# One audio tower: the group schedule of the middle stage, from 43 slots to 34 slots that wrap into the next group

**Trace summary.** One profiled execution on the slowest core, in us unless ns is written; L12 is line 12 of the kernel. 1 busy time (PEld: TensorE's weight loads), 2 busy tenths in 40 slices (PEclk: granted clock), 3 DMA queues, 4 the chain that ended last, 5 costly groups with the idle time before them and its releaser, 6 DMA issues. The chain is left out here.

```text
span 3465.5 us, 55683 instructions
## 1 busy us (share of the span) xinstructions
PE 2876.9 (83%) x15156; PEld 2417.7 (70%) x15156; DVE 2354.1 (68%) x7723; ACT 1876.6 (54%) x3526; POOL 1221.7 (35%) x1042
## 2 busy tenths in 40 slices
PE   7998788888888888888888888888888854998885
PEld 5886577777777777777777777777777743777664
DVE  3221677777777777777777777777777734776774
ACT  2110556565655565556556555665565533766664
POOL 0000232233332232323322223232222332888887
PEclk9998899999999999999999999999999967999998
DMA  5331310000000000000000000000000006998986
GB/s 164 112 125 61 134 44 15 14 16 15 16 17 22 15 15 14 16 16 16 16 22 15 14 14 17 15 16 19 19 15 14 14 15 201 220 216 207 210 206 120
DMA packets 138668, 212.53 MB, mean 61 GB/s; under 512 B 42720, under 2 KB 106720, under 8 KB 128352
## 3 DMA queue, kind: packets, MB, share of 16 engines
q1 hardware_dynamic: 71984, 175.26, 15.7%
q0 software_dynamic: 64896, 35.24, 7.7%
q10 hardware_dynamic: 1584, 0.15, 0.0%
HBM read 145.23 MB, written 64.87 MB: 61 GB/s over the span
## 5 line engine op out<-in xcount | busy, mean ns | idle before, releaser
L1093 POOL TENSOR_TENSOR g_lo<-g_raw,g_hi 128x444 fp32r<-128x444 f32 x256 | 288.7, 1128 | 991.9 <-ACT g_hi L874 991.9
L790 PE MATMUL bank<-ident,a 111*111 111x111 f32 (+3 forms) x2048 | 322.4, 280 | 323.1 <-ACT a L851 318.2
L851 ACT ACTIVATE a<-bank,ntau 111x221 f32<-111x221 f32 (+1 forms) x1024 | 399.5, 443 | 339.7 <-DVE ntau L1013 336.8
L790 PEld LDWEIGHTS bank<-ident,a 111*111 111x111 f32 (+3 forms) x2048 | 230.7, 157 | 455.8 <-ACT a L851 397.7
L1530 POOL DMA_INDIRECT out_T<-yrow,ids x280 | 452.1, 1615 | 152.2 <-issue 82.7
L804 PE MATMUL bank<-at_full,v_full 111*128 111x222 f32 (+1 forms) x2048 | 496.4, 366 | 0.0
L753 PE MATMUL bank<-k_full,q_only 128*111 128x222 f32 (+1 forms) x2048 | 488.3, 362 | 1.9 <-ACT a L851 1.9
L997 DVE MAX8 cand<-bank 111x8 f32<-111x221 f32 (+1 forms) x1024 | 353.1, 386 | 188.3 <-PE bank L753 179.9
L753 PEld LDWEIGHTS bank<-k_full,q_only 128*111 128x111 f32 (+1 forms) x2048 | 361.1, 181 | 65.0 <-issue 17.3
L878 ACT ACTIVATE at_full<-bank 111x442 f32<-111x442 f32 x512 | 272.5, 532 | 222.7 <-PE bank L790 221.9
L1000 DVE MATCH_REPLACE8 z_rest<-cand,bank 111x221 f32<-111x221 f32 (+1 forms) x1024 | 379.7, 379 | 0.0
(11 more groups left out here) (213 smaller groups left out, 6056.9 us busy)
## 6 DMA issues: line engine op xcount, KB each, us to landing
wb<-wblk SPq DMA_DIRECT2D x70, 1024.0 KB
raw<-in_xT SPq DMA_DIRECT2D x32, 792.0 KB, 5.7
xr<-bins SPq DMA_DIRECT2D x70, 288.0 KB, 3.5
wblk<-wpack SPq DMA_DIRECT2D x9, 1024.0 KB, 4.8
h_scratch<-stage SPq DMA_DIRECT2D x8, 888.0 KB, 5.0
h_next<-h_scratch SPq DMA_DIRECT2D x32, 222.0 KB, 6.4
h_res<-h_scratch SPq DMA_DIRECT2D x32, 222.0 KB, 5.2
out_T<-brow SPq DMA_DIRECT2D x32, 222.0 KB
```

The lines of the kernel that those rows point to most:

```text
L790: last = nc.tensor.transpose(at[0:NI[jc], jc * TP + c * IC:jc * TP + c * IC + NI[c]], a[u % 2][0:NI[c], c, jc * IC:jc * IC + NI[jc]], iden ...
L851: last = nc.scalar.activation(a[u % 2][0:NI[c], c, 0:T], z[u % 2][0:NI[c], c * TP:c * TP + T], ACT.Relu, bias=ntau[0:NI[c], u, c:c + 1])
L1093: nc.gpsimd.tensor_tensor(g_lo[d % 2][:], g_raw[d % 2][:], g_hi[d % 2][:].bitcast(F32), ALU.subtract).then_inc(g_lo_done, 1)
```

**Starting point.**

- median of 3 runs: 3465.8 us (3459.92 to 3471.63)
- the profiled execution: time, span: 3467.36 us, 3465.5 us
- mean granted TensorE clock: 0.946
- busy: TensorE, VectorE: 2876.9 us (83%), 2354.1 us (68%)
- busy: ScalarE, GpSimd: 1876.6 us (54%), 1221.7 us (35%)

**Reference program.**

```python
# h: (64, 221, 128) tokens, 3 patch embeddings concatenated
h = h + _L0_attn_ref(_layernorm(h), W_qkv, W_out, b_out)
h = h + _L0_ffn_ref(_layernorm(h), ...)

def _L0_attn_ref(x, W_qkv, W_out, b_out):        # 8 heads of 64
    qkv = x @ W_qkv
    q, k, v = to_heads of the three parts
    sim = einsum('bhid,bhjd->bhij', q, k) * 64 ** -0.5
    attn = sparsemax(sim)                        # max(sim - tau, 0), tau from the sorted row
    out = einsum('bhij,bhjd->bhid', attn, v)
    return out @ W_out + b_out

def _L0_ffn_ref(x, ...):                         # 2 shared experts, 8 routed, top 2
    shared = sum of 2 experts: gelu(x @ sw1 + sb1) @ sw2 + sb2
    probs = softmax(x @ gate_w.T + gate_b); top_v, top_i = top_k(probs, 2)
    routed = sum over the 2 chosen: top_v * (gelu(x @ rw1 + rb1) @ rw2 + rb2)
    return shared + routed
```

**Patch.** The list has 34 slots. Units start every two slots, scores at slot 2u; the transposes of unit u stand in slot 2u + 4, behind the scores of unit u + 2, and its values in slot 2u + 5. Those of unit 15 fall into slots 0 and 1 of the following body, and so do the attention's output (slot 2) and the second layer norm (slots 3, 5 and 7), which are now part f of that body and use the shared banks. The value projections of heads 4 to 7 move to slots 2 to 8 of their own group. The shared experts' up products are given slots by a table, with the down product three slots behind. In a slot, TensorE does scores, transposes, up, down, shared products and values in this order, and ScalarE does the relu before the gelu.

```diff
-SLOTS = 43
+SLOTS = 34
 SBLOCKS = NSH * FB
-UP_EVERY, DN_AFTER = 4, 3
+DN_AFTER = 3
...
 def scores_at(s):
-    return unit_at(s, -1) if s > 3 else {0: 1, 2: 2}.get(s)
-
-
-SCORES0_AT, ATTENTION0_AT = 38, 40
+    return unit_at(s, 0)
 
 
 def attention_at(s):
 
 
 def transposes_at(s):
-    return unit_at(s, 2)
+    return unit_at(s, 4) if s else UNITS - 1
 
 
 def values_at(s):
-    return unit_at(s, 4) if s > 5 else 0 if s == 5 else None
-
-
-OUT_AT, OVER_AT = 35, 32
+    return unit_at(s, 5) if s != 1 else UNITS - 1
+
+
+OUT_AT, OVER_AT = 2, 31
...
-SHARED = {1: [("logits", 0, "f")], 3: [("xrow", 0, "f")], 9: [("prefix", 0, "f")], 33: [("base", 0, "f")],
-          5: [("q", 2, "h")], 6: [("k", 2, "h")], 14: [("q", 3, "h")], 16: [("k", 3, "h")],
-          10: [("mean", 0, "n")], 12: [("var", 0, "n")], 18: [("spread", 0, "n")],
-          20: [("v", (0, 0, 0), "n")], 22: [("q", 0, "n")], 24: [("v", (0, 1, 0), "n")],
-          25: [("k", 0, "n")], 26: [("v", (1, 0, 0), "n")], 28: [("v", (1, 1, 0), "n")],
-          30: [("q", 1, "n")], 32: [("k", 1, "n")],
-          34: [("v", (0, 0, 1), "n")], 36: [("mean2", 0, "h")], 37: [("v", (0, 1, 1), "n")],
-          40: [("v", (1, 0, 1), "n")], 42: [("v", (1, 1, 1), "n")]}
-EXP_AT, SOFTMAX_AT, TOP2_AT, IDS_AT = 4, 4, 5, 6
-COMBINE_AT = 32
+SHARED = {2: [("v", (0, 0, 1), "h")], 3: [("mean2", 0, "f")], 4: [("v", (0, 1, 1), "h")], 5: [("var2", 0, "f")],
+          6: [("v", (1, 0, 1), "h")], 7: [("spread2", 0, "f")], 8: [("v", (1, 1, 1), "h")], 9: [("logits", 0, "f")],
+          10: [("q", 2, "h")], 11: [("xrow", 0, "f")], 12: [("k", 2, "h")], 13: [("mean", 0, "n")],
+          15: [("prefix", 0, "f"), ("q", 3, "h")], 16: [("k", 3, "h")], 17: [("var", 0, "n")], 19: [("spread", 0, "n")],
+          21: [("v", (0, 0, 0), "n")], 22: [("v", (0, 1, 0), "n")], 24: [("q", 0, "n")],
+          25: [("v", (1, 0, 0), "n")], 26: [("k", 0, "n")], 28: [("v", (1, 1, 0), "n")],
+          31: [("q", 1, "n")], 32: [("k", 1, "n")], 33: [("base", 0, "f")]}
+UP_AT = {9: 0, 11: 1, 14: 2, 16: 3, 19: 4, 21: 5, 24: 6, 26: 7}
+EXP_AT, SOFTMAX_AT, TOP2_AT, IDS_AT = 10, 11, 13, 12
+COMBINE_AT = 31
 
 
 def scatter_at(s):
-    return (s - 12) // 3 if s % 3 == 0 and 12 <= s < 36 else None
-
-
-SQUARE1_AT, SQUARE2_AT = 11, 37
-
-LN2 = {38: "var", 40: "spread"}
+    return (s - 17) // 2 if s % 2 and 17 <= s < 33 else None
+
+
+SQUARE1_AT, SQUARE2_AT = 14, 4
...
+            def unit_count(body, u, more):
+
+                return body.at(u + more - (UNITS if u == UNITS - 1 else 0), h=UNITS)
+
+            def unit_part(body, u):
+
+                return u is not None and (body.f if u == UNITS - 1 else body.h)
...
+            def pe_transposes(pe, body, u):
+
+                wait(pe, at_full_done, unit_count(body, u, 0))
+                pe.wait_ge(relu_done, unit_count(body, u, 1))
...
             def pe_body(pe, body):
                 for s in range(SLOTS):
-                    d = up_at(s)
-                    if body.f and d is not None:
...
                     if body.h and scores_at(s) is not None:
                         pe_scores(pe, body, scores_at(s), this_group(body))
-                    if body.n and s == SCORES0_AT:
-                        pe_scores(pe, body, 0, next_group(body))
-                    d = dn_at(s)
-                    if body.f and d is not None:
...
-                    u = transposes_at(s)
-                    if body.h and u is not None:
-                        wait(pe, at_full_done, body.at(u, h=UNITS))
-                        pe.wait_ge(relu_done, body.at(u + 1, h=UNITS))
...
-                    u = values_at(s)
-                    if body.h and u is not None:
...
-                    if body.h and s in LN2:
-                        what = LN2[s]
-                        if what == "var":
-                            pe.wait_ge(ln2_sq, body.at(1, h=1))
-                        else:
-                            pe.wait_ge(ln2_rs, body.at(1, h=1))
-                        ln_product(pe, z[1], what, h2).then_inc(ln2_pe, 1)
+                    if unit_part(body, transposes_at(s)):
+                        pe_transposes(pe, body, transposes_at(s))
+                    if body.f and up_at(s) is not None:
+                        pe_up(pe, body, up_at(s))
+                    if body.f and dn_at(s) is not None:
+                        pe_dn(pe, body, dn_at(s))
                     for k, _, what, arg in uses(body, s):
                         pe_shared(pe, body, k, what, arg)
+                    if unit_part(body, values_at(s)):
+                        pe_values(pe, body, values_at(s))
...
             def act_body(act, body):
                 for s in range(SLOTS):
...
+                    if body.h and attention_at(s) is not None:
+                        act_attention(act, attention_at(s), this_group(body))
                     d = up_at(s)
                     if body.f and d is not None:
                         wait(act, g_lo_done, body.at(d - 1, f=SBLOCKS))
                     if body.f and s == EXP_AT:
                         act.wait_ge(lg_done, body.at(1, f=1))
                         nc.scalar.activation(ex[:], lg[:], ACT.Exp).then_inc(ex_done, 1)
-                    if body.h and attention_at(s):
-                        act_attention(act, attention_at(s), this_group(body))
-                    if body.n and s == ATTENTION0_AT:
-                        act_attention(act, 0, next_group(body))
                     if body.f and d is not None:
                         act.wait_ge(gelu_done, body.at(d + 1, f=SBLOCKS))
                         nc.scalar.activation(g_hi[d % 2][:], g_raw[d % 2][:], ACT.Copy).then_inc(g_hi_done, 1)
                     u = transposes_at(s)
-                    if body.h and u is not None:
-                        act.wait_ge(at_done, body.at(u + 1, h=UNITS))
+                    if unit_part(body, u):
+                        act.wait_ge(at_done, unit_count(body, u, 1))
...
+                elif what == "spread2":
+                    dve.wait_ge(sh_done, done)
+                    nc.vector.tensor_tensor(x2f[:], xc[:], sh[:, 0:NT], ALU.mult).then_inc(free, 1)
+                    dve.drain()
+                    nc.vector.tensor_copy(x2_hi[:], x2f[:])
+                    dve.drain()
+                    nc.vector.tensor_tensor(x2_lo[:], x2f[:], x2_hi[:].bitcast(F32), ALU.subtract).then_inc(x2_done, 1)
...
             def dve_body(dve, body, newton):
-                for s in range(SLOTS + 1):
+                for s in range(SLOTS):
+                    if body.f and s == OUT_AT:
+                        dve.wait_ge(res_loaded, body.at(1, f=1) * 16)
+                        dve.wait_ge(y_done, body.at(1, f=1))
+                        nc.vector.scalar_tensor_tensor(out=h2[:], in0=y[:, 0:NT], scalar=bo[:], in1=h_res[:],
+                                                       op0=ALU.add, op1=ALU.add).then_inc(h2_done, 1)
                     if body.f and s == COMBINE_AT:
                         dve.wait_ge(dn_done, body.at(1, f=1))
                         nc.vector.scalar_tensor_tensor(out=acc[:], in0=dn[:, 0:NT], scalar=sb2_sum[:], in1=h2[:],
                         dve.drain()
                         nc.vector.tensor_tensor(worst[:], worst[:], over[:], ALU.max)
                         dve.drain()
-                    if body.h and s == OUT_AT:
-                        dve.wait_ge(res_loaded, body.at(1, h=1) * 16)
-                        dve.wait_ge(y_done, body.at(1, h=1))
-                        nc.vector.scalar_tensor_tensor(out=h2[:], in0=y[:, 0:NT], scalar=bo[:], in1=h_res[:],
-                                                       op0=ALU.add, op1=ALU.add).then_inc(h2_done, 1)
-                    if body.h and s in LN2:
-                        dve.wait_ge(ln2_pe, body.at({"var": 1, "spread": 2}[LN2[s]], h=2))
-                        if LN2[s] == "var":
-                            nc.vector.tensor_scalar(ve[:], z[1][0:IC, 0:4], EPS, None, ALU.add).then_inc(ln2_ve, 1)
-                        else:
-                            nc.vector.tensor_tensor(x2f[:], xc[:], z[1][:, 0:NT], ALU.mult)
-                            dve.drain()
-                            nc.vector.tensor_copy(x2_hi[:], x2f[:])
-                            dve.drain()
-                            nc.vector.tensor_tensor(x2_lo[:], x2f[:], x2_hi[:].bitcast(F32), ALU.subtract).then_inc(x2_done, 1)
                     if body.f and s == SOFTMAX_AT:
                         softmax(dve, body)
                     if body.f and s == TOP2_AT:
                         top2(dve, body)
-                    if body.n and s == SCORES0_AT:
-                        threshold(dve, 0, newton, next_group(body))
```

More of the change, by code:

```diff
@@ L533, in build @@
             x2_done = sem("x2_done")
-            ln2_pe = sem("ln2_pe")
             z_done = sem("z_done")
@@ L616, in this_group @@
                 return lambda count, each: body.at(count, h=each)
```

(95 more changed lines are left out.)

**Predicted.** TensorE and VectorE, each needing about 65 us a period, were taken to bound the kernel; with 2.5 us for overlap the period is 67.5 us. 3465.8 - 282 + 6 is about 3190 us, between 3125 and 3290.

**Effect.** Run time went down by 3.2%.

The changed kernel took 3355.43 us (median of 4 runs, 3344.51 to 3364.3), the kernel before 3463.28 us beside it: a ratio of 0.9684, 95% interval 0.9649 to 0.9718. That is 107.9 us less. Forecast were 276 us less.

What follows compares the result with a forecast made beforehand.

Steps and rivals of the forecast that it cites:

- The stage's period: Middle stage, 32 groups one after the other: period falls from 76.58 us to 67.5 us, 9.1 us less, times 31.
- VectorE's work: Middle stage: 65.2 us a period on VectorE once its waits for TensorE, 11.4 us a period, are taken off.
- The two waits named: TensorE before the transposes for ScalarE's thresholded scores, 9.3 us a period, and VectorE in the second layer norm; both go.
- the allowance for overlap: Late in the group, four value projections meet shared-expert products and TensorE has more work per unit: 2.5 us, an estimate.
- has the next unit's scores already: At the moved transposes, one unit later behind the next scores: VectorE already holds the next unit's scores; no separate size.
- 6 us for the last group: End of the stage: the last group alone becomes longer by its layer norm, some 6 us.
- time handed back and forth: Between TensorE and VectorE: some 11.4 us a period, from VectorE's waits for scores and in the second layer norm.
- The prediction's way to a slower kernel: Eight down products each stall 1.5 us for GpSimd's remainder behind the relu: 12 us a period, about 3550 us; slower 0.04.

**Why the prediction was right in direction and wrong in size.**

The forecast was 3190 us, the measured time is 3355.4 us. The kernel did get faster, by 108 us where 276 us were forecast. The main cause of the shortfall is that the value products stayed one slot behind the transposes that were moved: with the values alone moved one slot later the kernel took 3274.8 us, 81 us less. A unit below is one head of one batch row, 16 in a group.

**What held.** The stage's period, the time from one group to the next, was the right thing to count: it fell from 76.74 to 73.26 us, and 31 times that is the measured 108 us. VectorE's work was put at 65.2 us a period, and the trace of the kernel before gives 63.8 us: the sum had left 21 us of smaller waits in 1000 us among the work. After the change it is 63.4 us. The two waits named were taken away: TensorE no longer waits for the relu before the transposes, and VectorE's waits in the second layer norm fell from 80.1 us of 1000 (44.4, 21.3 and 14.4) to 1.1 us.

**What brought the gain.** With the transposes alone put back to their old place the kernel took 3380.2 us, 25 us more than the changed kernel and 85 us less than the kernel before. So about a quarter of the gain hangs on the later transposes, and the other three quarters came with the rest of the schedule. The trace points to the second layer norm: from the end of the attention to its first work on the new group's second unit, VectorE was idle 8.7 us a period, 6.2 of them in the layer norm, and the passage from one group to the next (the seam) now holds 3.3 us. That part was not moved alone, so its share is read from the trace, not shown by a run.

**The step that failed** is the allowance for overlap: 2.5 us a period were added for two engines at 65 us that cannot overlap perfectly, on the ground that VectorE "has the next unit's scores already". The forecast period of 67.5 us held 65.2 us of VectorE work and 2.3 us of idle time; measured are 63.4 us of work and 9.9 us of idle time. That is 5.8 us more, times 31 some 179 us. The forecast missed by 165 us and not 179, mostly because it added 6 us for the last group and started from a period of 76.58 us where the mean is 76.74.

The largest part of the idle time, and the main cause of the small gain, is a new wait of TensorE. The change moved the transposes a unit later but left the value products one slot behind them. Their operand is ScalarE's copy of the transposes, and in ScalarE's program order that copy follows the next unit's relu, often a gelu too. TensorE therefore stood 4.3 us a period before the values, the next scores came behind the values, and VectorE stood 4.8 us a period before the scores of seven units. With the values one slot later, behind the next scores, and nothing else moved, the kernel took 3274.8 us: 81 us less, about half of the 165 us between forecast and result. VectorE's waits for scores fell from 114.8 to 49.3 us of 1000.

The second part is the seam, 3.3 us a period, where two causes lie side by side. The list has 34 slots and 16 units, so its slot 32 starts no scores, and the next group's first scores come behind ScalarE's relu of the last unit; and the turn of the loop itself costs VectorE 3.1 us. Scores issued early gained 15 us at most, a loop with two groups in a turn nothing (3356.3 us). With values late and scores early, the second group in each turn took 21 to 31 us off: 3248.2 us for 3269.4 us, and every second seam fell from 3.1 to 0.2 us. The prediction saw neither cause, though the turn stood in the trace of the kernel before. VectorE's timeline there, and the loop's own instructions on VectorE at the same place (durations in ns, first and last start in us):

```profile
1511.89 0.62 DVE L1068 TENSOR_TENSOR x_lo<-x2f,x_hi 128x444 fp32r<-128x444 f32 x1
1515.21 0.69 DVE L997 MAX8 cand<-bank 111x8 f32<-111x221 f32 x2 [2.70 <-PE bank L753]
```

```profile
L609 DVEq COMPARE_BRANCH x1: 63/63/63, 1512.0 to 1512.0; - x1
L609 DVEq FUSED_REGOPS x1: 63/63/63, 1515.0 to 1515.0; - x1
```

The wait bears the name of the scores, but in nearly all turns they had been ready for 0.5 to 1.0 us, and VectorE started 0.11 us behind the loop's last register instruction. So 2.5 us a period of the waits for scores, which the prediction counted as time handed back and forth, ended with the turn, which the change does not touch; ahead of the loop, where nothing turns, the same wait was 1.8 us.

The third is a wait that grew when the others shrank: VectorE's for GpSimd's `pairs` of the gate, which stands behind a remainder product in GpSimd's order. It is 0.45 us a period in the changed kernel and 2.4 us once the values are late. Times 31 that is 74 us, and would cover the 58 us from 3248.2 to the forecast 3190; it was not tried.

**The other side.** The prediction's way to a slower kernel was a stall of each down product for GpSimd's remainder. No such wait appears among TensorE's waits in the kernel after.

**Ruled out.** TensorE's three waits for ScalarE to empty a bank or write the squares, 4.9 us a period, look like a cause in the list of waits. With values late and scores early they are still there, 5.3 us a period, and VectorE waits for scores 0.4 us a period: TensorE has the time.

**What to carry to other kernels.**

When a step is moved later to hide its wait, move what consumes it by as much: follow each result through the program order of every engine it crosses, since a copy on another engine stands behind whatever that engine does next. When two engines are each busy nearly all of a period, the allowance for their overlap is the forecast; list, unit by unit, what must be issued before the next unit's first operation, and look for places in the list where nothing is issued. A gap whose name changes from a semaphore to "issue" when the semaphore is served early has a second cause beneath it.

**What the runs showed of the hardware.**

A turn of the loop on VectorE cost 3.1 to 3.4 us from the last instruction of a body to the first of the next, against 0.2 us between two bodies in the same turn. With two bodies in a turn, values late and scores early, one such turn lies between 1044.89 and 1047.99 us. The loop's own instructions on VectorE there (durations in ns, first and last start in us):

```profile
L603 DVEq COMPARE_BRANCH x1: 63/63/63, 1045.0 to 1045.0; - x1
L603 DVEq FUSED_REGOPS x1: 63/63/63, 1047.8 to 1047.8; - x1
```

The branch itself lasts 0.06 us, and VectorE's next record starts 2.7 us behind its end. On the other engines the next record follows the branch within 0.25 us at the median, so the long turn is VectorE's own. The Trainium skill, "Advanced Engine Details and Errata", section "Control Flow Timing", gives about 51 ns for a branch and 108 ns for compare-and-branch; the trace has 63 ns for the latter, and the whole turn is some 2.9 us longer than no turn, so the measurement decides here. What fills the rest was not tried.

VectorE's scan over two operands stretches while GpSimd subtracts. All engines, kernel after:

```profile
1568.11 1.11 POOL L1090 TENSOR_TENSOR g_lo<-g_raw,g_hi 128x444 fp32r<-128x444 f32 x1 [1.95 <-ACT g_hi L875]
...
1568.44 0.87 DVE L1016 TENSOR_TENSOR_SCAN sums<-seg,cand 111x32 f32<-111x32 f32 x1
```

```profile
1565.41 0.22 DVE L1016 TENSOR_TENSOR_SCAN sums<-seg,cand 111x32 f32<-111x32 f32 x1
```

The same scan took 0.22 us when GpSimd was not subtracting, and 0.87 us here, ending about as the subtraction ends. The Trainium skill, "GPSIMD Engine Reference", section "Architecture", says that GpSimd's memory port is shared with VectorE; the trace agrees, with these two numbers. Between 1000 and 2000 us of the changed kernel, 67 of 217 scans touched a subtraction and took 0.88 us at the median; the others took 0.22 us. In the kernel before as many did (65 of 208), but they took 0.43 us, so the new order did not put more scans beside the subtractions: it let them meet for longer. The scan's mean rose from 299 to 388 ns. The step behind it, which is stretched in the same way, fell from 294 to 244 ns, so the two together changed little. With the transposes alone put back they took 300 and 192 ns.
